# DLRM tower on eight cores: contraction sets interleaved with the last field turns, six turn banks, products dealt anew

## The diff under test

TensorE's queue is reordered: the sets V0 and V1 stand among the turns of fields 13 to 15, and the chains are paired anew. Turned fields use six banks; two of them serve later as `sum_bank` and `proj_bank`. GpSimd makes rows 8 and 13 and six pairs of row 14, VectorE the others (93 and 27 pairs as before, in 16 and 5 instructions). The projections are 8 matmul calls of 512 columns in place of 32 of 128. The squares of fields 12 to 15 are one instruction.

```diff
--- before.py
+++ after.py
@@ -55,10 +55,9 @@
 
 
 
-POOL_SEGMENTS = [(8, 0, 8), (9, 0, 8), (12, 0, 4), (12, 4, 4), (12, 8, 3)]
-VEC_SEGMENTS = [(k, 0, k) for k in range(1, 8)] + [
-    (9, 8, 1), (10, 0, 3), (10, 3, 7), (11, 0, 1), (11, 1, 4), (11, 5, 6), (12, 11, 1), (13, 0, 5), (13, 5, 8),
-    (14, 0, 8), (14, 8, 6), (15, 0, 2), (15, 2, 4), (15, 6, 5), (15, 11, 4)]
+POOL_SEGMENTS = [(8, 0, 8), (13, 0, 8), (13, 8, 5), (14, 8, 3), (14, 11, 3)]
+VEC_SEGMENTS = [(k, 0, k) for k in (1, 2, 3, 4, 5, 6, 7, 9, 10, 11)] + [
+    (12, 0, 6), (12, 6, 6), (14, 0, 8), (15, 0, 2), (15, 2, 9), (15, 11, 4)]
 VEC_PAIRS = sum(n for _, _, n in VEC_SEGMENTS)
 POOL_PAIRS = sum(n for _, _, n in POOL_SEGMENTS)
 assert VEC_PAIRS + POOL_PAIRS == F * (F - 1) // 2
@@ -70,25 +69,29 @@
 V0, V1, V2, V3, V4, P0, MIX, DIAG, LAST_A, LAST_B = range(10)
 LOW, HIGH = 0, 1
 SETS = {
-    DIAG: (4, [("d", 0), ("d", 4), ("d", 8), ("d", 12)], LOW),
     V0: (4, [("v", 0), ("v", 4), ("v", 8), ("v", 12)], HIGH),
     V1: (4, [("v", 16), ("v", 20), ("v", 24), ("v", 28)], LOW),
     V2: (4, [("v", 32), ("v", 36), ("v", 40), ("v", 44)], HIGH),
     V3: (4, [("v", 48), ("v", 52), ("v", 56), ("v", 60)], LOW),
+    DIAG: (4, [("d", 0), ("d", 4), ("d", 8), ("d", 12)], LOW),
     P0: (4, [("p", 0), ("p", 4), ("p", 8), ("p", 12)], HIGH),
     V4: (4, [("v", 64), ("v", 68), ("v", 72), ("v", 76)], LOW),
     MIX: (4, [("p", 16), ("p", 20), ("v", 80), ("v", 84)], HIGH),
     LAST_A: (1, [("p", 24), ("p", 25), ("p", 26), ("v", 88)], LOW),
     LAST_B: (1, [("v", 89), ("v", 90), ("v", 91), ("v", 92)], HIGH),
 }
-SQUARES = [(0, 2), (2, 2), (4, 2), (6, 2), (8, 4), (12, 3), (15, 1)]
-
-CHAINS = [[V0, DIAG], [V1, V2], [V3, P0], [V4, MIX], [LAST_A, LAST_B]]
-DIAG_CHAIN = 0
+SQUARES = [(0, 2), (2, 2), (4, 2), (6, 2), (8, 4), (12, 4)]
+
+CHAINS = [[V0, V1], [V2, V3], [DIAG, P0], [V4, MIX], [LAST_A, LAST_B]]
+DIAG_CHAIN = 2
 CHAIN_BANK = [0, 1, 0, 1, 0]
 RELU_ORDER = [0, 1, 2, 3, 4]
 LAST_CHAIN = 4
-TB = 4
+TB = 6
+
+
+
+REUSE = {6: 10, 10: 14, 14: 16}
 
 
 def segments_before(segments, pairs):
@@ -174,8 +177,7 @@
 
         turn_bank = [ps(f"turn_bank{i}", [P, BANK]) for i in range(TB)]
         work_bank = [ps(f"work_bank{i}", [P, BANK]) for i in range(2)]
-        sum_bank = ps("sum_bank", [P, BANK])
-        proj_bank = ps("proj_bank", [P, BANK])
+        sum_bank, proj_bank = turn_bank[4:6]
 
         z_ps = [turn_bank[0][:, 0:O], turn_bank[1][:, 0:OV[0]]]
         zT_bank = turn_bank[2]
@@ -302,21 +304,19 @@
                                        accum_out=z[:, Z_ACT[l] + i:Z_ACT[l] + i + 1]).then_inc(z_of_act, 1)
 
             act.dma_start(early_sb[:, :], early[:, :]).then_inc(early_in, 16)
-            for f in range(F - 1):
+            for f in range(F):
                 turn_copy(f)
                 if 4 <= f < 8:
                     square(f - 4)
-                if f == 12:
+                if f == 11:
                     square(4)
             square(5)
-            turn_copy(F - 1)
-            square(6)
             act.wait_ge(early_in, 16)
             relu_chain(0)
+            relu_chain(1)
 
             act.wait_ge(proj_filled, 1)
             act.activation(proj[:, :, :], proj_bank[:, :], ACT.Copy).then_inc(proj_copied, 1)
-            relu_chain(1)
             relu_chain(2)
             relu_chain(3)
 
@@ -358,11 +358,11 @@
         @block.tensor
         def _(pe):
             def turn(f):
+                if f in REUSE:
+
+                    pe.wait_ge(xt_ready, REUSE[f] - TB)
+                    pe.wait_ge(vec_done, max(segments_of_row(k) for k in range(REUSE[f] - TB)))
                 pe.wait_ge(gathered[f], 16)
-                if f >= TB:
-                    pe.wait_ge(xt_ready, f - TB + 1)
-                    if segments_of_row(f - TB):
-                        pe.wait_ge(vec_done, segments_of_row(f - TB))
                 for h in range(H):
                     last = pe.transpose(turn_bank[f % TB][:, P * h:P * h + P], X[:, f, P * h:P * h + P], ident)
                 last.then_inc(turned, 1)
@@ -396,6 +396,9 @@
             def add_chain(c):
 
                 pe.wait_ge(work_drained, RELU_ORDER.index(c) + 1)
+                if c == RELU_ORDER[0]:
+                    pe.wait_ge(xt_ready, F)
+                    pe.wait_ge(vec_done, segments_of_row(10))
                 first, final = c == RELU_ORDER[0], c == RELU_ORDER[-2]
                 for j in range(4):
                     last = pe.matmul(sum_bank[32 * j:32 * j + 32, 0:P], pick_diag if c == DIAG_CHAIN else pick_twice,
@@ -403,16 +406,15 @@
                 if final:
                     last.then_inc(chains_summed, 1)
 
-            def project(quarter):
-
-                pe.wait_ge(xt_ready, 4 * quarter + 4)
+            def project():
+
+                pe.wait_ge(xt_ready, F)
+                pe.wait_ge(vec_done, segments_of_row(11))
                 for h in range(H):
                     for j in range(4):
-                        last = pe.matmul(proj_bank[32 * j:32 * j + 32, P * quarter:P * quarter + P], WT[:, h, 48:80],
-                                         XT[:, 4 * quarter + j, P * h:P * h + P], start=(quarter == 0 and h == 0),
-                                         stop=(quarter == 3 and h == H - 1))
-                if quarter == 3:
-                    last.then_inc(proj_filled, 1)
+                        last = pe.matmul(proj_bank[32 * j:32 * j + 32, :], WT[:, h, 48:80],
+                                         XT[:, 4 * j:4 * j + 4, P * h:P * h + P], start=(h == 0), stop=(h == H - 1))
+                last.then_inc(proj_filled, 1)
 
             def turn_proj():
                 pe.wait_ge(proj_copied, 1)
@@ -460,19 +462,21 @@
                 return pe.matmul(hidden1_ps[c], weights[:, c, :], inputs[:, :], start=start, stop=not start)
 
             pe.wait_ge(early_in, 16)
-            for f in range(F):
+            for f in range(13):
                 turn(f)
             contract(V0)
+            turn(13)
+            turn(14)
+            contract(V1)
+            turn(15)
+            contract(V2)
+            contract(V3)
+            project()
+            add_chain(0)
             contract(DIAG)
-            contract(V1)
-            for quarter in range(4):
-                project(quarter)
-            contract(V2)
-            add_chain(0)
-            contract(V3)
-            turn_proj()
             contract(P0)
             add_chain(1)
+            turn_proj()
             contract(V4)
             contract(MIX)
             add_chain(2)
```

## The computation

```python
# e: B x 16 x 256, one embedding row per field, gathered by ids
def cin(x, Ws, bs):                      # 3 layers
    xk, outs = x, []
    for i in range(3):
        z = einsum('bfe,bge->bfge', x, xk)          # products of all pairs of fields
        z = einsum('bcl,oc->bol', swapaxes(z.reshape(B, 256, 256), 1, 2), Ws[i]) + bs[i][None, :, None]
        z = sum(relu(z), axis=-1)                   # B x 16
        outs.append(z)
        xk = broadcast_to(z[:, :, None], (B, 16, 256))
    return concatenate(outs, axis=1)
h = concatenate([cin(e), dense_ctx], axis=1)        # B x 64
h = maximum(h @ W_top1 + b_top1, 0)                 # 512
h = maximum(h @ W_top2 + b_top2, 0)                 # 256
y = h @ W_top3
```

## Where the time went without the edit

| | |
|---|---|
| median of 3 runs | 67.84 us (67.46 to 68.52) |
| the profiled execution | 68.15 us |
| its span on the slowest core (shown below) | 66.3 us |
| spans of the eight cores | 64.8 to 66.3 us |
| PE busy | 46.6 us (70%) |
| DVE busy | 39.0 us (59%) |
| POOL busy | 37.8 us (57%) |
| ACT busy | 23.7 us (36%) |

### One profiled run, no edit

How to read it: one execution, slowest core, us unless ns; L and a number is a source line. 1 busy time by engine, 2 the same in 40 slices (tenths; PEclk the granted TensorE clock), 3 DMA queues, 4 the chain that set the end, 5 groups by cost and what they waited for, 6 DMA issues and landing times.

```text
span 66.3 us, 1025 instructions; the slowest of 8 cores (64.8 to 66.3 us)
## 1 busy us (share of the span) xinstructions
PE 46.6 (70%) x402; PEld 23.7 (36%) x402; DVE 39.0 (59%) x63; ACT 23.7 (36%) x61; POOL 37.8 (57%) x36
## 2 busy tenths in 40 slices
PE   0000384555475461999999999999949998999970
PEld 0000131321131130322228533243735555978930
DVE  1000024799986999999999920000059999952420
ACT  3400224377623353900040340040436754952320
POOL 1066886886886899999999990000019744800000
PEclk9999999999999999999999999999999999999999
DMA  0402433343443340287000000000000000000000
GB/s 0 123 0 79 101 126 89 91 133 91 86 128 101 79 126 32 45 312 292 10 0 0 0 0 0 10 0 0 0 0 5 0 0 5 10 0 0 0 0 0
DMA packets 1239, 3.44 MB, mean 52 GB/s; under 512 B 449, under 2 KB 594, under 8 KB 1106
## 3 DMA queue, kind: packets, MB, share of 16 engines
q0 software_dynamic: 768, 2.10, 11.9%
q1 hardware_dynamic: 322, 1.09, 4.7%
q10 hardware_dynamic: 144, 0.20, 1.1%
HBM read 3.38 MB, written 0.00 MB: 51 GB/s over the span
## 4 chain that ended last, share of the span: by engine, by line
PE 55%; DVE 24%; DMA 9%; issue 6%; POOL 2%; ACT 2%; ACTq 0%; DVEq 0%
PE work_bank L390 27%; DVE vec_pairs L534 22%; PE turn_bank L428 7%; PE sum_bank L428 5%; DMA X<-in_tbl,ids_sb 5%; DMA ids_sb<-in_ids 4%; PE proj_bank L411 3%; PE turn_bank L367 2%; POOL X L255 2%; PE work_bank L460 2%; PE proj_bank L501 1%; PE turn_bank L460 1%; PE turn_bank L501 1%; PE sum_bank L401 1%; PE proj_bank L420 1%
## 5 line engine op out<-in xcount | busy, mean ns | idle before, releaser
L534 DVE TENSOR_TENSOR vec_pairs<-turn_bank,XT 128x256 f32<-128x256 f32 (+7 forms) x22 | 26.9, 1279 | 10.6 <-ACT XT L283 8.3
L367 PE MATMUL turn_bank<-early_sb,X 128*128 128x128 f32 x32 | 10.9, 445 | 16.4 <-DMA X<-in_tbl,ids_sb 14.3
L255 POOL DMA_INDIRECT X<-in_tbl,ids_sb x16 | 15.4, 966 | 7.9 <-issue 4.6
L261 POOL TENSOR_TENSOR pool_pairs<-XT 128x2048 f32<-128x2048 f32 (+2 forms) x5 | 15.5, 3151 | 0.1
L390 PE MATMUL work_bank<-vec_pairs,early_sb 128*32 128x512 f32 (+1 forms) x108 | 14.0, 602 | 0.0
L248 POOL TENSOR_TENSOR X<-z,proj_pool 128x160 f32<-128x160 f32 (+4 forms) x9 | 6.2, 720 | 11.7 <-DVE z L544 9.6
L367 PEld LDWEIGHTS turn_bank<-early_sb,X 128*128 128x128 f32 x32 | 4.6, 204 | 22.3 <-DMA X<-in_tbl,ids_sb 12.7
L283 ACT ACTIVATE XT<-turn_bank 128x256 f32<-128x256 f32 x16 | 6.1, 382 | 15.4 <-PE turn_bank L367 13.2
L292 ACT ACTIVATE relued<-work_bank,early_sb 128x512 f32<-128x512 f32 x4 | 2.8, 688 | 13.3 <-PE work_bank L390 13.3
L300 ACT ACTIVATE X<-X,late_sb 128x256 f32<-128x256 f32 x11 | 5.5, 502 | 1.9 <-POOL X L248 1.9
L541 DVE TENSOR_SCALAR relued_last<-work_bank,early_sb 128x128 f32<-128x128 f32 x1 | 0.4, 353 | 9.5 <-PE work_bank L390 9.5
(11 more groups left out here) (59 smaller groups left out, 31.8 us busy)
## 6 DMA issues: line engine op xcount, KB each, us to landing
late_sb<-in_late SPq DMA_DIRECT2D x1, 1044.0 KB, 6.1
X<-in_tbl,ids_sb POOLq DMA_INDIRECT x16, 2.9
early_sb<-in_early ACTq DMA_DIRECT2D x1, 190.5 KB, 2.6
ids_sb<-in_ids SPq DMA_DIRECT2D x1, 8.0 KB, 2.8
mlp_a<-in_dense_t SPq DMA_DIRECT2D x1, 8.0 KB, 5.9
out_y<-y SPq DMA_DIRECT2D x1, 0.5 KB
```

The lines of the kernel that those rows point to most:

```text
L255: pool.indirect_dma_start(X[:, f, :], None, tables[f][:, :], bass.IndirectOffsetOnAxis(ap=ids_sb[:, f:f + 1], axis=0)).then_inc(gathered[f ...
L261: pool.tensor_tensor(pool_pairs[:, at:at + n, :], XT[:, k:k + 1, :].to_broadcast([P, n, HB]), XT[:, j:j + n, :], ALU.mult).then_inc(pool_d ...
L367: last = pe.transpose(turn_bank[f % TB][:, P * h:P * h + P], X[:, f, P * h:P * h + P], ident)
L534: vec.tensor_tensor(vec_pairs[:, at:at + n, :], turn_bank[k % TB][:, None, 0:HB].to_broadcast([P, n, HB]), XT[:, j:j + n, :], ALU.mult).th ...
```

## Timing with the edit

New time over old: 0.947, so faster.

| | before | after |
|---|---|---|
| median | 67.71 us (67.46 to 68.52, 4 runs) | 64.05 us (63.96 to 64.07, 4 runs) |
| ratio | | 0.947, 95% interval 0.943 to 0.950 |
| profiled execution | 68.15 us | 64.04 us |
| its spans, eight cores | 64.8 to 66.3 us | 61.1 to 62.2 us |
| V0 starts, small sets end (slowest core) | 27.34, 48.01 us | 22.81, 43.93 us |

The kernel is 5.3% faster. The whole difference lies ahead of the end of the small sets; the tail didn't change.

The account below looks back on a forecast made before the run. TensorE alone was taken to bound the kernel from 27.34 to 48.01 us; starting V0 at 22.76 and adding its steps ended the block at 44.5, 3.5 us sooner, tail unchanged: 64.4 us, 63.5 to 66.3 in 8 of 10 cases.

Parts of the forecast that it names:

- The block starts earlier: TensorE, start of V0: behind the turn of field 12, at 22.76 instead of 27.34 us.
- TensorE's work is unchanged: TensorE's block: the change removes almost no work; the projections keep their columns, about 1.75 us.
- Supply holds: VectorE, GpSimd: row 11 ready near 28 us (V2 asks at 30), VectorE's last near 38, GpSimd's end near 39.5.
- When the half pace ends: TensorE, early sets: half pace ends about 6.4 us after 22.07, near 28.5 us; before the change at 33.07.
- The sum: TensorE's steps from V0 added up: block ends at 44.5 us, 3.5 before 48.01; tail keeps its length; 64.4 us.
- the half pace holds to 33.07 us: TensorE: half pace ends as late as before, only about 1.3 us gained, 66.5 us; no chance of its own given.
- waits for products break up the sets: TensorE at half pace through V2, V3, projection and DIAG: four times 1.7 us more, about 71 us; slower by over 2%: 0.03.

## Afterwards

### Why the prediction was right, and which step missed

**The cause.** The kernel went from 67.71 to 64.05 us because TensorE contracts V0 and V1, the first two sets of products, in the time in which it had waited for the last gathered fields and for a free bank. With the new order of its queue and the pairing of chains that goes with it, but banks, rows and projections as before, the kernel took 64.04 us. With all sixteen turns put back ahead of the sets, and the rest of the change kept, it took 66.40 us.

**The block starts earlier: right.** The block is TensorE's work from the start of V0 to the end of the small sets. The forecast had V0 start behind the turn of field 12, at 22.76 instead of 27.34 us, and it started at 22.81. The turns of fields 13 to 15 now lie inside the block and take 1.24 us there, so the start is worth 4.53 - 1.24 = 3.29 us.

**TensorE's work is unchanged: right.** Without the turns, and once at full pace, the block holds 17.88 us of work (measured from 27.80 to 45.68 us in a kernel that ran V0 once to no use first). The projections took 1.75 us in 128 columns and 1.72 in 512.

**Supply holds: right.** The forecast was that products of pairs are always ready when TensorE asks for them. V2 and V3 started as soon as field 15 was turned and took 3.57 us together with no wait. VectorE's products ended at 37.7 us (forecast near 38), GpSimd's at 39.6 (39.5).

**When the half pace ends: missed.** At first TensorE takes 0.85 us for four matmuls of 512 columns, later 0.43 us. The forecast took this half pace to end some 6.4 us after TensorE became steadily busy, near 28.5 us, from the one core that it read. It ended near 26.5, 4.4 us after the turn of field 12 began. So V1 took 1.85 us where 2.2 were in the sum, and the turns of fields 13 and 14 0.87 where 1.38 were; V0 took 3.57 where 3.4 were, and the block ended at 43.93 instead of 44.5 us. The core that the forecast had read was the latest of eight. Of the kernel before, on core 6, the weight loads between four matmuls each:

```profile
29.76 0.20 PEld L390 LDWEIGHTS work_bank<-squares,early_sb 128*32 128x32 f32 x4 [0.66 <-issue]
30.37 0.12 PEld L390 LDWEIGHTS work_bank<-squares,early_sb 128*32 128x32 f32 x4 [0.42 <-issue]
30.80 0.12 PEld L390 LDWEIGHTS work_bank<-squares,early_sb 128*32 128x32 f32 x4 [0.31 <-issue]
```

Full pace is there 3.2 us after V0's first load at 27.19 (on the slowest core: 5.8 us). Over the eight cores of the kernel before it was 3.2 to 5.8 us. The Trainium skill, TensorE: Matmul & The Clock Gate, section "What's actually happening", has the engine at 1.2 GHz by default and at 2.4 GHz after activity, with a point of change that differs from run to run by 0.5 us either way. The trace agrees with two levels of which one is half the other (0.85 and 0.43 us for the same four matmuls). For the point of change the measurement decides: between the cores of one run it differed by 2.6 us.

**The sum.** On the slowest cores the half pace cost 20.67 - 17.88 = 2.79 us before and 21.12 - 1.24 - 17.88 = 2.00 us after. The gain in the profiled executions is 3.29 + 0.79 = 4.08 us, which is 48.01 - 43.93; in the medians it is 3.66 us, since the profiled execution of the kernel before was 0.4 us above its median. The forecast was 64.4 us, from a gain of 3.5 us; that it came so near is partly luck: the block ended 0.6 us sooner than forecast, and the medians show 0.4 us of that gain less than the traces. Nor are the 0.79 us shown to come from the new order: with all turns first and the rest of the change kept the half pace cost 20.07 - 17.88 = 2.19 us, so the order took off 0.2 us of it. The other 0.6 us are less than what the cores of one run differ by.

**What didn't happen.** The forecast named two other ways: the half pace holds to 33.07 us (66.5 us), or waits for products break up the sets (71 us). Neither was seen. Nor is the load of the late weights behind the half pace: between 28 and 30 us the DMA share is 0.81 in both kernels, and the loads ahead of four matmuls lie 0.85 us apart in that stretch before and 0.43 us after.

**What the other parts are worth.** With all turns first, six banks and the new deal of rows let field 15 be turned at 25.46 instead of 26.68 us, and the kernel took 66.40 us, 1.2 us less than the kernel before on the same chip (67.57). In the new order field 15 is turned behind V1, and this wait is hidden. Two remedies for the same idle time don't add.

**Useful work or pace.** With TensorE kept as busy between fields 12 and 15 by running V0 once to no use and again behind the turns, the kernel took 65.31 us: better than with the turns first and no such run (66.40), where the first four sets took 9.19 instead of 7.00 us, and slower than the changed kernel (64.05). Keeping the engine busy is worth something even if the work is thrown away; useful work is worth more.

### What to carry to other kernels

An engine that runs its queue in order idles through every late input that stands ahead of work that is ready: put the ready work between the late inputs, and only then ask whether more buffers are needed. When TensorE runs the first stretch at half pace, read the moment of the change on every core; in the kernel before, the slowest core (66.3 us) was the one where it came last, 5.8 us after V0's first load, and the two where it came first (3.2 and 3.3 us) took 64.9 and 64.8 us. Before adding the gains of two remedies, check that they don't remove the same idle time.

### What had not been expected of the hardware

The granted clock in the rows reads 1.00 in both kernels while the same four matmuls take 0.85 us in one stretch and 0.43 us in the next. The clock column doesn't show this first half pace; the spacing of the weight loads does. One window of the kernel before, then the same window after (window in us, then busy time and count of PE, PEld, DVE, ACT, POOL, the granted clock, DMA share, GB/s):

```profile
28.00:30.00 2.00, 2.00 (x16) 0.55 (x12) 2.00 (x2) 0.29 (x1) 2.00 (x2) 1.00 0.81 292
```

```profile
28.00:30.00 2.00, 2.00 (x22) 0.62 (x18) 2.00 (x2) 0.46 (x2) 2.00 (x2) 1.00 0.81 288
```

TensorE is busy without a gap in both, at a clock of 1.00 and under the same DMA share, and 16 matmuls fall into the window before and 22 after. (Those that only begin or end in it are counted, and two of the 22 are of 128 columns, so the pace itself is better read from the loads.)

A later half pace the column does show. In the kernel that filled the gaps of the changed order with second turns, TensorE on core 7 stood idle for 2.79 us ahead of the turn of field 14 at 27.55 us. The column of that core, after 15 slices of 9 and one of 8, falls to 5 tenths at 27.2 us (a slice is 1.70 us). The loads are 0.85 us apart until both change near 37 us:

```profile
PEclk9999999999999998555556999999999999999999
```

```profile
35.79 0.20 PEld L393 LDWEIGHTS work_bank<-vec_pairs,early_sb 128*32 128x32 f32 x4 [0.66 <-issue]
37.62 0.12 PEld L393 LDWEIGHTS work_bank<-vec_pairs,early_sb 128*32 128x32 f32 x4 [0.31 <-issue]
```

So a granted clock of 0.50, the lower of the engine's two levels, goes with the same 0.85 us as the first half pace. It also shows where the low mean clock of 0.925 on that core comes from: it follows a wait, and is no cause of it.

ScalarE stops making its copies for some us on cores 5 and 7. Timeline of the kernel before, core 7:

```profile
21.73 0.38 ACT L283 ACTIVATE XT<-turn_bank 128x256 f32<-128x256 f32 x1 [1.62 <-PE turn_bank L367]
26.81 0.39 ACT L283 ACTIVATE XT<-turn_bank 128x256 f32<-128x256 f32 x1 [4.70 <-remote]
```

It had 4.70 us without a copy there, and core 5 had 4.71. After the change core 7 copied field 12 only at 26.87 us, though it had been turned at about 22.1, while the slowest core, 2, copied it at 22.85. In both kernels this falls where VectorE has work in stock for most of the time, and neither core was the slowest before. With turns added to TensorE's queue it came sooner, in the worst case from 17.4 us on, and lasted up to 7.04 us. Two kernels with such turns took 0.8 and 1.5 us more than the same kernels without them (64.85 against 64.05, 67.90 against 66.40); the third took 69.83 us, with a lower mean clock on cores 5 and 7 (0.93 to 0.98) in every execution, so its distance isn't set against the others. What ScalarE waits for there wasn't found.
